# Differential attention of the third layer: score products over four batches of queries at a time, and lambda moved into the inverted sums

### What is the reference?

```python
q = rope(x @ Wq.T)          # (b, 16 heads, 32 tokens, 8)
k = rope(x @ Wk.T)
v = x @ Wv.T                # (b, 8 heads, 32 tokens, 16)
probs = softmax(q @ k^T / sqrt(8))          # per batch and head, 32 x 32
lam = exp(sum(lq1 * lk1)) - exp(sum(lq2 * lk2)) + LAMBDA_INIT
diff = probs[:, :, 0] - lam * probs[:, :, 1]     # the two heads of each pair
attn = diff @ v
attn = attn * rsqrt(mean(attn ** 2) + 1e-5) * (1 - LAMBDA_INIT)
x = x + attn @ Wo.T
```

### What was edited?

Scores are now made with the queries of eight batches spread by heads (by ScalarE, not GpSimd) as the one operand and the keys spread by groups of batches (ScalarE again) as the other, in eight products of 128x128 for a pair of tiles, into two sets of two banks in turn. The partitions of the scores thus hold queries of one group in four; lambda and the sign are a number per partition (`LAMC`), which one pass multiplies in together with the inverted sum. The transpose takes all 1,024 columns, and the value product, whose values are laid out block by block, adds both heads of a pair and puts out each head's own part, so that VectorE only copies it. The values are made per pair within the loop. The `block_` functions go.

```diff
-        def block_scores(pe, name, fixed, u, read):
...
-        def block_softmax_scalar(act, name):
...
+        def spread_scalar(act, name, src, u, ready):
+            act.wait_ge(sem(ready), since(ready, u // 2 + 1))
+            for h in range(4):
+                m = act.activation(MASKED[:, 8 * u:8 * u + 8, h * Q:(h + 1) * Q],
+                                   src[:, 8 * u * Q:(8 * u + 8) * Q].rearrange("p (b q) -> p b q", q=Q), ACT.Copy,
+                                   scale=cst("in_four")[:, h * Q:h * Q + 1])
+            m.then_inc(sem(name + "_masked"), 2)
...
+        def difference_vector(dve, out):
+            for u in range(PAIRS + 2):
+                if u < PAIRS:
...
+                    dve.tensor_reduce(mx, s4, AX.X, ALU.max)
+                    dve.drain()
+                    dve.tensor_tensor(sm, s4, over(mx, 3, Q), ALU.subtract).then_inc(sem("l2a_s_read"), 1)
+                if 1 <= u <= PAIRS:
...
+                    dve.tensor_reduce(total, pr, AX.X, ALU.add)
+                    dve.drain()
+                    dve.reciprocal(inv, total)
+                    dve.drain()
+                    dve.scalar_tensor_tensor(out=pr, in0=pr, scalar=LAMC[:, 4:5], in1=over(inv, 2, Q), op0=ALU.mult, op1=ALU.mult)
+                    dve.drain()
+                    if n >= 2:
+                        dve.wait_ge(sem("l2a_o"), since("l2a_o", n - 1))
+                    dve.transpose(PTH[:, n % 2], SMH[:, n % 2]).then_inc(sem("l2a_pt"), 1)
+                if u >= 2:
+                    n = u - 2
+                    dve.wait_ge(sem("l2a_o"), since("l2a_o", n + 1))
+                    dve.tensor_copy(out[:, 2 * n * P:(2 * n + 2) * P], ps[:, 4 + n % 2, 0:2 * P]).then_inc(sem("l2a_y"), 1)
...
         def l2a_tensor(pe):
+            own = w("L2_attn_Wv").rearrange("p (g j d) -> p j g d", g=4, j=2)
+            def vtile(u):
...
+                for b in range(8):
+                    n = 8 * u + b
+                    for h in range(4):
+                        m = pe.matmul(ps[32 * h:32 * h + 32, 4 + u, 2 * b * Q:2 * (b + 1) * Q], XN[:, n * Q:(n + 1) * Q],
+                                      own[:, h // 2], start=True, stop=True)
+                m.then_inc(sem("l2a_hv"), 1)
...
-            block_tensor(pe, "l2a", A2, TOK, "_s_read", 64)
+            vtile(0)
+            heads_tensor(pe, "l2a", vtile, None, False)
...
         def l2a_scalar(act):
...
-            block_softmax_scalar(act, "l2a")
+            def vtile(u):
+                act.wait_ge(sem("l2a_hv"), since("l2a_hv", u + 1))
+                for j in range(2):
+                    m = act.activation(VBD[:, 8 * u:8 * u + 8, :].rearrange("p b (g j d) -> p j (b g) d", g=4, j=2)[:, j],
+                                       ps[:, 4 + u, :].rearrange("p (c d) -> p c d", d=2 * HD), ACT.Copy, scale=LAMC[:, j:j + 1])
+                m.then_inc(sem("l2a_vs"), 1)
+            def operands(u):
+                act.wait_ge(sem("l2a_krope"), since("l2a_krope", u // 2 + 1))
+                own_groups_scalar(act, own_groups(u), A3[:, 2 * u * P:(2 * u + 2) * P]).then_inc(sem("l2a_ot"), 1)
+                spread_scalar(act, "l2a", A2, u, "l2a_qrope")
+            def between(u):
+                vtile(u - 1)
+                if u + 1 < PAIRS:
+                    operands(u + 1)
+            operands(0)
+            operands(1)
+            heads_scalar(act, "l2a", between)
+            vtile(PAIRS - 1)
...
         def l2a_vector(dve):
...
+            dve.scalar_tensor_tensor(out=LAMC[:, 4:5], in0=LAMC[:, 3:4], scalar=NEG_LAMBDA[:], in1=LAMC[:, 2:3], op0=ALU.mult, op1=ALU.add)
...
-            block_softmax_vector(dve, "l2a", A4)
+            difference_vector(dve, A4)
...
         def l2a_gpsimd(pool):
...
-            spread(pool, "l2a", A3, "l2a_krope")
```

More of the change, by code:

```diff
@@ L144 @@
     "k_projected": [(n, 2) for n in ("l0x_k", "l0a_k", "l2a_k", "l3a_k")],
-    "v_projected": [(n, 2) for n in ("l2a_v")],
-    "v_copied": [(n, 2) for n in ("l1a_vc", "l2a_vc")],
+    "v_copied": [("l1a_vc", 2)],
     "q_copied": [(n, 2) for n in ("l0x_qc", "l1f_qc", "l2a_qc", "l2f_xl", "l3a_qc")],
@@ L154 @@
     "block_o": [(n + "_o", 4) for n in ("l0x", "l0a", "l2a", "l3a")],
-    "block_o_read": [(n + "_o_read", 4) for n in ("l0a", "l2a")],
+    "block_o_read": [("l0a_o_read", 4)],
     "block_y": [(n + "_y", 4) for n in ("l0x", "l2a", "l3a")],
@@ L258, in build @@
         MASKED = part_of_shared(0, "p (b c) -> p b c", b=B, c=P)
[L259 to L262, removed]
         KALL = part_of_shared(0, "p (b k) -> p b k", b=B, k=KEYS)
@@ L601, in build, with heads_tensor @@
         INVS = DIFF[:].rearrange("p r h q -> p (r h q)").rearrange("p (r c) -> p r c", r=4)
-        def heads_tensor(pe, name, vtile):
+        def heads_tensor(pe, name, vtile, after=CAUSB, sums=True):
             for u in range(PAIRS + 2):
@@ L611, in heads_tensor @@
                         pe.wait_ge(sem(name + "_s_read"), since(name + "_s_read", u - 1))
-                    heads_products(pe, 2 * (u % 2), MASKED, own_groups(u), u, CAUSB).then_inc(sem(name + "_scores"), 1)
+                    heads_products(pe, 2 * (u % 2), MASKED, own_groups(u), u, after).then_inc(sem(name + "_scores"), 1)
                     if u + 1 < PAIRS:
@@ L620, in heads_tensor @@
                         pe.wait_ge(sem(name + "_y"), since(name + "_y", n - 1))
-                    heads_sums(pe, 4 + n % 2, PTH[:, n % 2])
+                    if sums:
+                        heads_sums(pe, 4 + n % 2, PTH[:, n % 2])
                     heads_outputs(pe, 4 + n % 2, VBD[:, 8 * n:8 * n + 8], PTH[:, n % 2]).then_inc(sem(name + "_o"), 1)
@@ L2091, in build @@
         LSM = sb("LSM", [P, 4])
-        def l2a_tensor(pe):
+        LAMC = sb("LAMC", [P, 5])
+        def difference_vector(dve, out):
+            for u in range(PAIRS + 2):
+                if u < PAIRS:
+                    bank = 2 * (u % 2)
+                    s4 = ps[:, bank:bank + 2, :].rearrange("p i (c k) -> p i c k", k=Q)
+                    sm = SMH[:, u % 2].rearrange("p (i c k) -> p i c k", i=2, k=Q)
+                    mx = ST[:, 0, 32 * (u % 2):32 * (u % 2) + 32].rearrange("p (i c) -> p i c", i=2)
+                    dve.wait_ge(sem("l2a_scores"), since("l2a_scores", u + 1))
+                    dve.tensor_reduce(mx, s4, AX.X, ALU.max)
+                    dve.drain()
+                    dve.tensor_tensor(sm, s4, over(mx, 3, Q), ALU.subtract).then_inc(sem("l2a_s_read"), 1)
+                if 1 <= u <= PAIRS:
+                    n = u - 1
+                    pr = SMH[:, n % 2].rearrange("p (c k) -> p c k", k=Q)
+                    total, inv = ST[:, 1, 0:32], ST[:, 2, 0:32]
+                    dve.wait_ge(sem("l2a_exp"), since("l2a_exp", n + 1))
+                    dve.tensor_reduce(total, pr, AX.X, ALU.add)
[11 more added lines that the diff above has]
+                    dve.tensor_copy(out[:, 2 * n * P:(2 * n + 2) * P], ps[:, 4 + n % 2, 0:2 * P]).then_inc(sem("l2a_y"), 1)
@@ new lines, in l2a_tensor @@
+        def l2a_tensor(pe):
+            own = w("L2_attn_Wv").rearrange("p (g j d) -> p j g d", g=4, j=2)
+            def vtile(u):
+                if u == 1:
+                    pe.wait_ge(sem("l2a_krope"), since("l2a_krope", 2))
+                for b in range(8):
[4 more added lines that the diff above has]
+                m.then_inc(sem("l2a_hv"), 1)
@@ L2098, in l2a_tensor @@
             project(pe, cst("rot"), A0, (6, 7), "l2a_qr", [("l2a_qc", 1)])
[L2099 to L2102, removed]
-            pe.wait_ge(sem("l2a_vc"), since("l2a_vc", 2))
-            pe.wait_ge(sem("l2a_krope"), since("l2a_krope", 2))
-            block_tensor(pe, "l2a", A2, TOK, "_s_read", 64)
+            vtile(0)
+            heads_tensor(pe, "l2a", vtile, None, False)
             inverse_tensor(pe, "l2a", 0, A1, "pair_mean", (0, 4))
@@ L2118, in l2a_scalar @@
                 act.activation(half(A0, h), ps[:, 4 + h, :], ACT.Copy, scale=SHAPE_SCALE).then_inc(sem("l2a_qc"), 1)
-            for h in HALVES:
-                act.wait_ge(sem("l2a_v"), since("l2a_v", h + 1))
-                act.copy(half_tok(TOK, h), ps[:, h, :]).then_inc(sem("l2a_vc"), 1)
-            block_softmax_scalar(act, "l2a")
+            def vtile(u):
[16 more added lines that the diff above has]
+            vtile(PAIRS - 1)
             load_root_table(act)
@@ L2137, in l2a_vector @@
             dve.tensor_scalar(NEG_LAMBDA[:], NEG_LAMBDA[:], LAMBDA_INIT, None, ALU.subtract)
+            four = cst("batch_of").rearrange("p (j i) -> p j i", i=2)
+            dve.tensor_tensor(LAMC[:, 0:2], four[:, :, 0], four[:, :, 1], ALU.add)
+            dve.tensor_tensor(LAMC[:, 2:4], four[:, 0], four[:, 1], ALU.add)
+            dve.drain()
+            dve.scalar_tensor_tensor(out=LAMC[:, 4:5], in0=LAMC[:, 3:4], scalar=NEG_LAMBDA[:], in1=LAMC[:, 2:3], op0=ALU.mult, op1=ALU.add)
             ln_vector(dve, 7)
```

### Where does the old version spend its time?

One profiled execution on the slowest core, in us unless ns is written; L12 is line 12 of the kernel. 1 busy time (PEld: TensorE's weight loads), 2 busy tenths in 40 slices (PEclk: granted clock), 3 DMA queues, 4 the chain that ended last, 5 costly groups with the idle time before them and its releaser, 6 DMA issues.

```text
span 949.7 us, 24413 instructions
## 1 busy us (share of the span) xinstructions
PE 800.6 (84%) x10670; PEld 478.4 (50%) x10670; DVE 581.7 (61%) x976; ACT 372.4 (39%) x619; POOL 207.0 (22%) x253
## 2 busy tenths in 40 slices
PE   5787899998999986877672579899999767999998
PEld 2546644445866664443241346586555445444443
DVE  2866487834766775567868763576677458435342
ACT  5446365434433342362332232344334333454431
POOL 1225056541245430000050000124543040000000
PEclk9887899999999997587675689999999756999999
DMA  6020203711300005002240006230000500031000
GB/s 245 3 86 2 68 4 103 244 55 37 99 3 2 3 2 200 3 1 83 97 177 2 2 1 202 62 95 2 3 3 2 179 2 2 23 108 49 23 0 22
DMA packets 22587, 54.57 MB, mean 57 GB/s; under 512 B 4145, under 2 KB 6970, under 8 KB 22226
## 3 DMA queue, kind: packets, MB, share of 16 engines
q1 hardware_dynamic: 22482, 53.02, 16.9%
HBM read 52.39 MB, written 0.62 MB: 56 GB/s over the span
## 4 chain that ended last, share of the span: by engine, by line
PE 70%; DVE 17%; DVEq 4%; ACT 4%; issue 3%; DMA 2%; SPq 0%
PE ps L1362 7%; PE ps L2525 7%; PE ps L2508 6%; PE ps L582 3%; PE ps L1394 3%; PE ps L410 3%; PE ps L1298 3%; PE ps L1255 3%; PE ps L1082 3%; PE ps L364 3%; PE ps L1061 3%; PE ps L1067 3%; PE ps L1259 3%; PE ps L318 2%; PE ps L340 2%
## 5 line engine op out<-in xcount | busy, mean ns | idle before, releaser
L1381 ACT ACTIVATE PTXB<-ps 128x1024 f32<-128x1024 f32 x64 | 65.6, 1025 | 101.1 <-PE ps L1373 51.5
L1304 DVE TENSOR_REDUCE RX<-ps 128x4 f32<-128x1028 f32 x64 | 78.6, 1229 | 24.4 <-PE ps L1298 24.0
L1362 PE MATMUL ps<-SHARED 64*128 64x256 f32 x512 | 72.6, 400 | 3.4 <-ACT PTXB L1381 3.0
L2561 ACT ACTIVATE SHARED<-ps,BIAS 128x512 f32<-128x512 f32 x72 | 49.2, 688 | 61.5 <-PE ps L2525 51.6
L1199 POOL TENSOR_TENSOR SHARED<-SCRATCH 128x512 f32<-128x512 f32 x36 | 50.2, 1415 | 69.5 <-ACT SCRATCH L1117 69.5
L1420 POOL TENSOR_TENSOR SHARED<-SCRATCH,CST 128x1024 f32<-128x1024 f32 x16 | 31.8, 1998 | 139.5 <-DVE SCRATCH L2413 112.9
L1362 PEld LDWEIGHTS ps<-SHARED 64*128 64x128 f32 x512 | 47.3, 186 | 25.7 <-issue 20.6
L2525 PE MATMUL ps<-SHARED,TURNS 128*128 128x512 f32 x128 | 59.6, 593 | 0.5 <-ACT SHARED L2561 0.5
L2508 PE MATMUL ps<-XN,TURNS 128*128 128x512 f32 x128 | 59.7, 595 | 0.0
L376 ACT ACTIVATE SCRATCH<-SCRATCH 128x512 f32<-128x512 f32 x28 | 17.6, 630 | 93.5 <-DVE SCRATCH L386 93.5
L426 POOL TENSOR_TENSOR SHARED<-SCRATCH,CST 128x512 f32<-128x512 f32 x32 | 43.4, 1390 | 49.7 <-DVEq L2481 27.5
(11 more groups left out here) (465 smaller groups left out, 1620.2 us busy)
## 6 DMA issues: line engine op xcount, KB each, us to landing
PTXB<-in_ctx SPq DMA_DIRECT2D x32, 257.0 KB, 2.7
TURNS<-in_l2f_w SPq DMA_DIRECT2D x16, 512.0 KB, 5.5
TURNS<-in_ctx SPq DMA_DIRECT2D x8, 514.0 KB, 4.3
TURNS<-in_ctx_tok SPq DMA_DIRECT2D x8, 512.0 KB, 5.9
TURNS<-in_l3f_w SPq DMA_DIRECT2D x1, 3584.0 KB, 13.4
TURNS<-in_l0f_w SPq DMA_DIRECT2D x2, 1536.0 KB, 7.9
PX<-combine_rows SPq DMA_DIRECT2D x6, 512.0 KB, 4.1
TOK<-combine_rows SPq DMA_DIRECT2D x6, 512.0 KB, 5.0
```

The lines of the kernel that those rows point to most:

```text
L1304: dve.tensor_reduce(NEGMAX[:, 4 * b:4 * b + 4], ps[:, 0:4, 0:KEYS], AX.X, ALU.max, negate=True).then_inc(sem(n + "_mx"), 1)
L1362: pe.matmul(ps[:, 4 + r, c * 2 * P:(c + 1) * 2 * P], KALL[64 * r:64 * r + 64, b, c * P:(c + 1) * P], QB[64 * r:64 * r + 64, b % 16, :], st ...
L1381: act.activation(PTX[:, b % 2], ps[:, 4:6, :], ACT.Exp).then_inc(sem(n + "_ex"), 1)
```

### How long did it take before?

| what | value |
|---|---|
| time, median of 3 | 952.2 us (949.08 to 952.97) |
| time of the profiled execution | 951.53 us |
| span of the profiled execution | 949.7 us |
| busy over the span: PE, DVE, ACT, POOL | 84%, 61%, 39%, 22% |
| chain that ended last, by engine: PE, DVE | 70%, 17% |
| granted TensorE clock, 483 to 491 and 491 to 499 us | 0.92, 0.94 |
| granted TensorE clock, each 8 us from 499 to 539 us | 0.50 |
| DVE busy in 491 to 499, 507 to 515, 515 to 523, 523 to 531 us | 7.78, 7.55, 7.54, 7.24 of 8 us |
| PE busy in 499 to 507, 507 to 515, 515 to 523, 523 to 531 us | 3.04, 2.61, 1.09, 2.07 of 8 us |
| ACT, four copies of 128x256 by groups (last layer's attention, 784.33 us) | 1.70 us |
| score products of one pair in this block (L443, 64 instructions), at 493.89 and 499.67 us | 1.06, 1.52 us |
| first maximum of the block's loop begins (L500); last head sum ends (L481) | 497.01 us; 532.7 us |

### What was predicted before the run?

VectorE was taken to bound the loop: 4.8 us fewer passes and queries 2 to 2.5 us earlier, partly given back, end the loop 3.5 to 4 us sooner. Forecast 948.3 us, range 944.0 to 951.5.

### Did it help?

The kernel needs nearly the same time, 0.46% less.

The kernel after takes 946.1 us (median of 6 executions, 944.43 to 947.7). The ratio to the kernel before is 0.9954 with a 95% interval of 0.9934 to 0.9974: faster by 0.46%, some 4.4 us of 952.2 (2.5 to 6.3 us by the interval). The two medians themselves differ by 6.1 us.

What follows compares the result with a forecast made beforehand.

Steps and rivals of the forecast that it cites:

- VectorE bounds the loop: Attention loop, 497.01 to 532.7 us: VectorE almost never rests; its passes shrink about 1.2 us a pair, 4.8 us in all.
- GpSimd's spreads slow the rotary part: Rotary part: 512-column products take 1.75 us beside the spreads, about 0.69 elsewhere; without them queries are ready 2 to 2.5 us earlier.
- Part of it is given back: Before the first scores: ScalarE's copies and eight full-array products leave the first maximum moving only from 497.0 to about 496 us.
- Waits of 0.8 and 2.2 us: In the loop's second and third pair, VectorE waits about 0.8 and 2.2 us for operands and scores.
- A gain of 3.5 to 4 us: End of the loop: near 529 us instead of 532.7; the square root and projection behind it stay.
- The queue drains: In the loop, per pair of tiles: two queue drains go too, with no size of their own given.
- The way to the slower side: TensorE at half clock before first scores, ScalarE's copies late: about 4 us of new VectorE waits, about 954 us; slower 0.06.
- A higher clock behind the loop: Behind the loop: more matmul work might raise the TensorE clock, for some 2 to 3 us more gain.

Runs made afterwards that it cites:

- VectorE's savings alone: Kernel before, old products and spreads, without lambda pass, head mask and head sums; transpose of 1,024 columns and a 256-column copy instead: ratio to before 0.9949.

### Why was the prediction right?

Lengths here are from the profiled executions. The block reaches from the second subtraction of the mean in the norm ahead of it to the same subtraction in the next norm; its loop from the first maximum to the end of VectorE's last output; its rotary part from the first query product to the last query addition.

The main cause is VectorE's smaller work in the attention's loop. VectorE is the engine that the loop waits for; the change took 4.58 us of passes from it (31.68 to 27.10 us busy) and the loop went from 35.67 to 31.74 us. With a lambda pass and a head mask put back as additional work, nothing else changed, the kernel went from 0.9954 of the time before to 1.0006; the kernel before without its lambda pass, head mask and head sums, but with its old products and spreads, came to 0.9949. A smaller cause is that GpSimd's spreads no longer slow VectorE ahead of the loop: 3.18 us, of which 1.91 us were given back.

The prediction (948.3 us, 944.0 to 951.5) had these causes and the way; the kernel took 946.1 us. That the forecast gain of 3.9 us lies near the 4.4 us of the ratio is partly luck: in the profiled executions the block alone gained 5.20 us, since several terms were put too small.

- "VectorE bounds the loop", 1.2 us a pair less and 4.8 us in all: right. The passes lost 4.58 us and the gaps and drains between them another 0.7 us. The terms as listed add up to 1.30 us a pair and not 1.2: the two head sums of a pair, put at 0.83 us, overlap and take 0.75 us of VectorE's time, and the pass that takes lambda along costs 0.06 us more, which was not listed.
- GpSimd's spreads slow the rotary part, and without them the queries are ready 2 to 2.5 us earlier: right in kind, too small. From the start of the block to the last query addition it took 17.98 us before and 14.80 after, 3.18 us less: 2.65 us in the rotary part of the queries (6.78 to 4.13 us) and 0.53 us in the key addition ahead of it (1.22 to 0.69 us). The two products (1.06 us less each) and three additions (0.53, 0.31 and 0.30 us less) that the forecast names add up to about that, 3.3 us. Moving only the spreads to ScalarE gave 4.14 us for the rotary part, and GpSimd products put back into the new kernel gave 6.79 us again. The Trainium skill, "GPSIMD Engine Reference", section Specifications, says that GpSimd shares its SBUF interfaces with VectorE and that a VectorE instruction with two SBUF inputs contends with it. The traces agree: passes with two SBUF inputs took 1.75 and 1.00 us beside GpSimd and 0.69 us without it, a pass with one input in PSUM 0.68 us in both.
- Part of it is given back, since ScalarE's copies and the slower full-array products stand ahead of the first scores, so that the first maximum moves by about 1 us only: right. Measured from the start of the block, it came at 16.71 us instead of 17.90, 1.19 us earlier; VectorE waited 1.91 us for the first scores where it had not waited before.
- Waits of 0.8 and 2.2 us before the second and third pair's maximum: measured 0.67 and 1.88 us. The reason given holds too: the third pair's products began when ScalarE had spread that pair's queries.
- "A gain of 3.5 to 4 us" at the end of the loop: this is the term that was mis-sized. From the start of the block to the end of the loop the kernel needs 48.45 us instead of 53.57, a gain of 5.12 us. The loop was put at 33 us (496 to 529); it took 31.74. Added up, the forecast's own terms give about 4.5 us: 1 us at the first maximum and 4.8 us of passes, less 3.0 us of waits in place of the 1.70 us that VectorE waited for the second pair's scores before. The queue drains were named without a size; the gaps and drains of the loop fell from 1.9 to 1.2 us. The two waits for scores came out 0.45 us shorter than placed, and the wait for the last output, which was not in the sum, grew from 0.43 to 0.90 us.
- The way to the slower side, VectorE waiting for scores in each pair, did not happen: the fourth pair's scores were there in time, and the waits in the loop came to 3.45 us against 2.1 before.
- A higher clock behind the loop, for which 2 to 3 us were held out: not seen in the block, open behind it. The granted clock in the loop rose from 0.51 to 0.72 with TensorE 15.75 instead of 9.46 us busy, but it was back at 0.50 from 523 to 531 us, and the stretch from the loop to the next norm took 8.80 us instead of 8.88. A higher clock is not the cause of the gain in the block either: in the kernel before without its lambda pass, head mask and head sums the clock in the loop was 0.54, and the block was 5.00 us shorter. But the stages behind the block took 405.8 us instead of 408.1. In the three traces with the new products they took 405.5 to 406.7 us, in the three with the old ones 407.2 to 408.3. Most of the difference arose about 200 us behind the block, in the last layer, where among others four products of a norm took 1.94 us instead of 2.86. One trace of each kernel does not tell whether the change did that or scatter.

The two parts of the change do not add up. In the kernel before, moving the spreads to ScalarE alone made the block 2.73 us shorter, and VectorE's savings alone 5.00 us, together 7.73; the whole change made it 5.20 us shorter. Of the missing 2.5 us, 0.94 us is the longer wait for the first scores (1.91 us against 0.97 with the old products) and 0.78 us lies in the loop, which waits for ScalarE's operands and full-array products before the second and third maximum. The remaining 0.8 us lies, in equal parts, in the stretches ahead of the rotary part and behind the loop. Apart from the 0.53 us of the key addition, the change does not touch them, and they differ from trace to trace (behind the loop from 8.25 to 9.41 us).

What stays open is the rest of the whole kernel's difference. The block explains 5.20 us, inside the 2.5 to 6.3 us of the ratio's interval; the medians differ by 6.1. In the two profiled executions the stages ahead of the block took 2.76 us more after the change (479.11 to 481.87 us at the norm) and those behind it 2.4 us less. Their code is the same but for three small passes ahead of the norm, which make the numbers per partition and delay VectorE there by some 0.2 us, in a wait for TensorE; they ran at different granted clocks. No run here tells whether anything but scatter lies in that.

### What carries over to other kernels?

In a software pipeline, add up the passes of the engine that never rests; a factor that can ride on a pass already there (here lambda, a number per partition, for 0.06 us) and a sum that a matrix product makes anyway are worth most of their time (4.58 us of passes saved, the loop 3.93 us shorter). Before moving work to an idle engine, follow what the first round then waits for: here ScalarE's copies and the full-array products took back 1.91 of the 3.18 us that VectorE had gained ahead of the loop. Work on GpSimd is not free for VectorE, even off the chain: look at the duration of the same VectorE pass with and without GpSimd beside it.

### What did the runs show of the hardware?

- VectorE's passes of 512 columns with two SBUF inputs took between 1.00 and 1.76 us beside GpSimd, against 0.69 us alone; GpSimd's own products took 1.70 us each (3.39 for two) while VectorE did the rotary part, against 1.25 us once it had moved on to the loop (2.49 for two). The Trainium skill, "SBUF — State Buffer", section SBUF: two separate sides, calls the shared ports an exclusive lock, in which the later of two instructions blocks. The trace fits that: with the GpSimd products put back, each of the four slowed query passes ended about 0.55 us after the GpSimd product that was running when it began (a pass at 495.61 us, the product at 495.06).
- The same first eight score products of a block took 2.05 us in one execution and 3.80 us in another, with nothing but GpSimd work added ahead of them; TensorE had been idle for 1.40 and 3.58 us just before, and the granted clock of the 8 us around them was 1.00 and 0.74 (1.00 is 2.4 GHz). A sum that rests on one TensorE clock for a short stretch is off by that much.
